# Transposing quantised rows by DMA instead of on TensorE, with the second product one tile later

### Which function is being tuned?

```python
x = x + cross_attention(layernorm(x), ctx, bias)            # 16 heads of 32, 77 keys, bias per head and row
xq = block_quant(layernorm(x))                              # blocks of 32: shared exponent, 3 mantissa bits
h  = gelu(einsum('bsk,nk->bsn', xq, block_quant(w_fc)) + b_fc)      # 512 -> 2048
hq = block_quant(h)
x  = x + einsum('bsk,nk->bsn', hq, block_quant(w_proj)) + b_proj    # 2048 -> 512

def block_quant(v):         # per block of 32 along the last axis
    e = floor(log2(max(max|v|, 2**-126)))
    return round(v / 2**(e - 3)) * 2**(e - 3)
```

### Which lines change?

SyncE issues a DMA transpose for each half of `hq`, from SBUF to `hq_t` in SBUF, for tiles 0 to 6. Tile 7 is transposed on TensorE as before. The second product of tile t-3, instead of t-2, stands in iteration t, behind the whole hidden product. GpSimd's quantisation waits for the landing of the transpose two tiles earlier. Result and store move one tile later, and ScalarE's copies stay for tile 7 alone.

```diff
+            def transpose_hidden(t):
+                at_least(sp, d_done, t - 1)
+                for hf in range(2):
+                    sp.wait_ge(hq_ready, 4 * t + 2 * hf + 2)
+                    sp.dma_start_transpose(hq_t[:, t % 2, hf * (FC // 2):(hf + 1) * (FC // 2), :],
+                                           hq[:, t % 2, hf * (F // 2):(hf + 1) * (F // 2)]
+                                           ).then_inc(hq_t_landed[t % 2][hf], 16)
...
+            sp.wait_ge(t2_done, G * TILES)
+            for t in range(TILES - 1):
+                transpose_hidden(t)
+                if t >= 3:
+                    store(t - 3)
+            for t in range(TILES - 4, TILES):
+                store(t)
...
             def quantize_hidden(t):
-                at_least(pool, t4_done, 2 * (t - 1))
+                if t >= 2:
+                    for hf in range(2):
+                        pool.wait_ge(hq_t_landed[t % 2][hf], 16 * (t // 2))
...
             def constants_h(t):
                 dve.wait_ge(h_exp, t + 1)
+                at_least(dve, hq_ready, 4 * (t - 1))
...
-                if 3 <= t < TILES:
-                    result(t - 3)
+                if 4 <= t <= TILES:
+                    result(t - 4)
...
             def second_product(t, hf):
...
-                pe.wait_ge(hq_t_ready, 2 * t + hf + 1)
+                if t < TILES - 1:
+                    pe.wait_ge(hq_t_landed[t % 2][hf], 16 * (t // 2 + 1))
+                else:
+                    pe.wait_ge(hq_t_ready, hf + 1)
...
+            for t in range(1, TILES):
+                pe.wait_ge(xq_t_ready, t + 1)
+                hidden(t, 0)
+                hidden(t, 1)
+                if t == 1:
+                    project_upper(TILES - 1)
+                    project_lower(TILES - 1)
+                    transpose_xq(t + 1)
+                    pe.wait_ge(wchunk_out, 2 * WCHUNKS)
+                hidden(t, 2)
+                hidden(t, 3)
                 if 1 < t < TILES - 1:
                     transpose_xq(t + 1)
+                if t >= 3:
+                    second_product(t - 3, 0)
+                    second_product(t - 3, 1)
+            for t in range(TILES - 3, TILES - 1):
+                second_product(t, 0)
+                second_product(t, 1)
+            for hf in range(2):
+                transpose_hq(TILES - 1, hf)
+            for hf in range(2):
+                second_product(TILES - 1, hf)
```

More of the change, by code:

```diff
@@ L205, in xattn_ffn @@
         hq_ready, t4_done, hq_t_ready = sem("hq_ready"), sem("t4_done"), sem("hq_t_ready")
+        hq_t_landed = [[sem(f"hq_t_landed{i}_{hf}") for hf in range(2)] for i in range(2)]
         d_done, y_ready, y_stored = sem("d_done"), sem("y_ready"), sem("y_stored")
@@ L301, in _, with store @@
                 load_chunk(t)
-            for t in range(TILES):
+            def transpose_hidden(t):
[5 more added lines that the diff above has]
+                                           ).then_inc(hq_t_landed[t % 2][hf], 16)
+            def store(t):
                 sp.wait_ge(y_ready, t + 1)
                 sp.dma_start(out[t * P:(t + 1) * P, :], x_all[:, t, :]).then_inc(y_stored, 16)
+            sp.wait_ge(t2_done, G * TILES)
[5 more added lines that the diff above has]
+                store(t)
             sp.wait_ge(y_stored, 16 * TILES)
@@ L502, in evacuate_hq @@
             def evacuate_hq(t, hf):
-                act.wait_ge(t4_done, 2 * t + hf + 1)
+                act.wait_ge(t4_done, hf + 1)
                 at_least(act, d_done, t - 1)
@@ L576, in _ @@
                     normalize2(2)
-            for t in range(1, TILES + 2):
+            for t in range(1, TILES):
                 if t + 2 < TILES:
                     normalize2(t + 2)
[L580 to L592, removed]
+                gelu(t, 0)
+                gelu(t, 1)
+                if t + 1 < TILES:
+                    evacuate_xq(t + 1)
+                gelu(t, 2)
+                gelu(t, 3)
+            for hf in range(2):
+                evacuate_hq(TILES - 1, hf)
         @block.vector
@@ L837, in _ @@
             moments2(TILES - 2)
-            for t in range(1, TILES + 3):
+            for t in range(1, TILES + 4):
                 prep = t + 2 < TILES
@@ L868, in _ @@
                     sums_x(t + 2)
-                if t >= TILES:
-                    result(t - 3)
+                if t > TILES:
+                    result(t - 4)
         @block.tensor
@@ L991, in transpose_hq @@
                 pe.wait_ge(hq_ready, 4 * t + 2 * hf + 2)
-                at_least(pe, hq_t_ready, 2 * (t - 1) + hf + 1)
                 for i in range(FC // 2):
```

### What did one profiled run look like?

One profiled execution on the slowest core, in us unless ns is written; L12 is line 12 of the kernel. 1 busy time (PEld: TensorE's weight loads), 2 busy tenths in 40 slices (PEclk: granted clock), 3 DMA queues, 4 the chain that ended last, 5 costly groups with the idle time before them and its releaser, 6 DMA issues.

```text
span 213.2 us, 4365 instructions; the slowest of 8 cores (208.7 to 213.2 us)
## 1 busy us (share of the span) xinstructions
PE 196.5 (92%) x1257; PEld 143.7 (67%) x1272; DVE 158.9 (75%) x248; ACT 123.2 (58%) x274; POOL 154.3 (72%) x141
## 2 busy tenths in 40 slices
PE   5479999988899999999999989999999999999884
PEld 5369867877678986989898848665454545545441
DVE  2599267798843949889798967979998897754841
ACT  0062523799818727788998968637454845347430
POOL 2398304797926768979897918596999999979550
PEclk9855599999999999999999999999999999999999
DMA  6999997137227071654600000000010101101021
GB/s 132 262 311 331 299 302 224 26 123 228 87 59 259 2 274 46 225 198 157 250 3 2 2 3 0 0 0 3 2 51 3 51 0 52 49 0 49 0 93 60
DMA packets 10048, 22.47 MB, mean 105 GB/s; under 512 B 1718, under 2 KB 2858, under 8 KB 9514
## 3 DMA queue, kind: packets, MB, share of 16 engines
q1 hardware_dynamic: 9834, 22.11, 32.1%
q0 software_dynamic: 192, 0.08, 0.2%
HBM read 19.91 MB, written 2.12 MB: 103 GB/s over the span
## 4 chain that ended last, share of the span: by engine, by line
PE 61%; POOL 9%; DVE 9%; issue 8%; DMA 6%; ACT 4%; SPq 1%; DVEq 0%; ACTq 0%; POOLq 0%
PE psum L986 13%; PE psum L1005 11%; POOL hid L337 3%; POOL hq L340 3%; PE psum L984 3%; PE psum L1021 3%; PE psum L933 3%; PE psum L995 3%; DMA hid<-w_proj 3%; PE psum L887 3%; PE psum L890 3%; PE psum L894 3%; DMA x_all<-x 3%; PE psum L922 2%; ACT prob L453 2%
## 5 line engine op out<-in xcount | busy, mean ns | idle before, releaser
L337 POOL TENSOR_TENSOR hid<-hid,hmag 128x2048 f32<-128x2048 f32 x8 | 29.2, 3651 | 15.0 <-DVE hmag L687 15.0
L453 ACT ACTIVATE prob<-prob,nmx 128x77 f32<-128x77 f32 x128 | 34.6, 351 | 2.1 <-DVE nmx L647 2.1
L986 PE MATMUL psum<-wfc_t,xn 128*128 128x512 bf16 x127 | 32.6, 379 | 0.1
L505 ACT COPY prob<-psum 128x1024 bf16<-128x1024 bf16 x16 | 16.1, 1013 | 24.4 <-PE psum L995 24.4
L340 POOL TENSOR_TENSOR hq<-hid,hmag 128x2048 bf16<-128x2048 f32 x8 | 29.2, 3649 | 1.1
L1005 PE MATMUL psum<-wpj_t,prob 128*128 128x512 bf16 x126 | 29.0, 379 | 0.4
L421 POOL TENSOR_TENSOR hq<-hid,hmag 128x512 bf16<-128x512 f32 x24 | 27.0, 1152 | 2.1 <-DVE hid L740 2.1
L677 DVE TENSOR_REDUCE ham<-hid 128x32 f32<-128x1024 f32 x16 | 19.1, 1211 | 3.7 <-DMA hid<-w_proj 3.7
L986 PEld LDWEIGHTS psum<-wfc_t,xn 128*128 128x128 bf16 x128 | 12.5, 98 | 13.8
L1005 PEld LDWEIGHTS psum<-wpj_t,prob 128*128 128x128 bf16 x128 | 12.2, 98 | 14.0 <-issue 1.3
L933 PE MATMUL psum<-pairs 124*128 124x66 f32 (+1 forms) x160 | 20.7, 272 | 0.9 <-DVE xn_lo L615 0.8
(11 more groups left out here) (113 smaller groups left out, 451.5 us busy)
## 6 DMA issues: line engine op xcount, KB each, us to landing
bias_in<-bias SPq DMA_DIRECT2D x8, 616.0 KB, 7.7
hid<-w_fc SPq DMA_DIRECT2D x4, 1024.0 KB, 11.4
hid<-w_proj SPq DMA_DIRECT2D x4, 1024.0 KB, 6.0
x_all<-x SPq DMA_DIRECT2D x8, 256.0 KB, 7.7
out<-x_all SPq DMA_DIRECT2D x8, 256.0 KB, 2.0
wfc_t<-wk SPq DMA_DIRECT2D x1, 1024.0 KB, 8.0
wpj_t<-wq SPq DMA_DIRECT2D x2, 512.0 KB, 10.1
wfc_t<-wv SPq DMA_DIRECT2D x1, 1024.0 KB, 12.5
```

What stands on the lines that cost most here:

```text
L337: nc.gpsimd.tensor_tensor(w, w, magic, ALU.add).then_inc(wchunk_sum, 1)
L453: last = nc.scalar.activation(part, part, ACT.Exp, bias=nmx[:, t % 2, h:h + 1])
L505: nc.scalar.copy(hq_t[:, t % 2, hf * (FC // 2):(hf + 1) * (FC // 2), :].rearrange("p a b -> p (a b)"), bank[T4_BANK + hf].bitcast(BF16)).t ...
L986: last = nc.tensor.matmul(bank[k], xq_t[:, t % 2, c, :], wfc_t[:, c, k * D:(k + 1) * D], start=False, stop=c == DC - 1)
```

### How long did it take before?

| | |
|---|---|
| time, median of 3 runs | 214.51 us |
| profiled execution | 214.81 us |
| its span on the slowest core, 0 | 213.2 us (cores 208.7 to 213.2) |
| busy: TensorE / VectorE / GpSimd / ScalarE | 92% / 75% / 72% / 58% |
| transposes of `hq` from 145 us on, L995 | 118 of 128x128, 9.0 us busy |
| copies of them, ScalarE L505 | 16, 16.1 us busy |
| second product, L1005 | 126 matmuls, 29.0 us busy |
| subtraction on GpSimd, L421 | 28 from 145 us on, 31.5 us busy |

### What did the forecast say?

The prediction took TensorE as the limit at 9.1 us per tile, with GpSimd next at 8.6. It summed 214.5 - 2.5 (earlier last quantisation) + 1 (the end) = 213 us, between 209 and 228.

### Did it help?

New time over old: 0.9882, so faster.

The changed kernel takes 211.75 us (median) against 214.56 us before: 2.8 us less. The ratio of the undisturbed executions, without one of 238.69 us before the change, is 0.9882, 95% interval 0.9862 to 0.9902: 1.2% faster. The profiled execution spans 210.9 us on its slowest core, core 1; before it was 213.2 us on core 0. Rows are of the slowest core of their run where no other is named. TensorE is busy 192.5 us (196.5 before), ScalarE 110.9 (123.2), VectorE 163.7 (158.9), GpSimd 153.5 (154.3).

A forecast was written before the change was run, and what follows sets the result against it.

The forecast's parts named there:

- TensorE falls from 9.1 to 8.2 us per tile: From about 150 us on, moving two transposes of 0.45 us per tile to the DMA queue shortens TensorE's tile.
- GpSimd takes over at 8.6 us: In the steady tiles GpSimd's 8.6 us of work becomes the limit; 0.3 to 0.5 us gained per tile, 2 to 3 in all.
- ScalarE's copies aren't the limit and count only at the last tile: ScalarE loses two evacuations per tile; this counts only at the last tile, where Gelu no longer stands behind them.
- The last quantisation ends about 2.5 us earlier: At the end of GpSimd's work, the last quantisation, ending at 205.5 us before, comes about 2.5 us earlier.
- The end gives back 1 us: At the tail, tile 6's DMA transposes take 5 us; under 4 us the tail would keep its length, so 1 us lost.
- The sum, 213 us: Whole kernel: 214.5 us less 2.5 for the earlier last quantisation, plus 1 for the end.
- The strongest way to the other side: DMA transposes take about 10 us per tile, delaying products 6 and 7: about 219 us; slower by over 2% had chance 0.37.

### Why was the prediction right?

The main cause: TensorE set the pace of the feed-forward part, 9.1 us per tile, and the change took 0.9 us of transposes per tile from it. The kernel became 2.8 us faster (214.56 to 211.75 us); with as many transposes put back on TensorE, beside those of the DMA, it took 215.15 us. The gain is no larger because GpSimd, at 8.5 us per tile, is the next limit: with one of its sums left out, the changed kernel took 209.54 us.

- *TensorE falls from 9.1 to 8.2 us per tile.* Its own work does: 8.21 us per tile on the two cores on which the granted clock had fallen for a while, so that it runs late and never waits for GpSimd. On the other six cores a tile takes it 8.5 us, since it waits for the rows that GpSimd quantises.
- *GpSimd takes over at 8.6 us, so a tile gains at most 0.3 to 0.5 us, over five or six tiles 2 to 3 us.* Right in the mechanism: 8.50 us per tile and no idle time in the steady tiles. Leaving out one of GpSimd's sums gave nothing before the change (214.25 us) and 2.2 us after it (209.54 us). The count of tiles was partly lucky. Up to tile 5 GpSimd is ahead by 1.0 us in all, 0.3 us in each of tiles 3 to 5 (its quantisation of tile 5 ends at 188.75 instead of 189.70 us). Tile 6 alone brings 1.4 us: GpSimd has no rows of a next tile to quantise any more and only 7.0 us of work, so before the change it waited 1.30 us there for the constants of a tile that TensorE handed on late.
- *ScalarE's copies aren't the limit and count only at the last tile.* Right in the first half: with copies of 1.0 us put back ahead of the Gelus the kernel took 211.14 us. At the last tile they lengthen GpSimd's wait by 0.3 us, and TensorE waits 0.4 us for GpSimd in place of 0.4 us for the first copy of tile 7, so there they don't show in the time either.
- *The last quantisation ends about 2.5 us earlier.* Too little: 205.47 to 201.93 us, 3.5 us. The quantisation of tile 6 ends at 195.7 instead of 198.0 us, which is what was forecast. The rest, 1.2 us, is the last tile, in which GpSimd waited 2.15 us for VectorE's sum before and two times 0.69 us after.
- *The end gives back 1 us, because the DMA transposes of tile 6 take about 5 us.* The size of 1 us held, the reason did not. Both halves land within 4.1 us, near the 5 us forecast, but product 6 doesn't wait for them: it starts at 198.85 us, when product 5 ends, in a chain without a gap. The first of them is issued at 195.10 us, when product 4 has ended (191.51 + 3.45 = 194.96) and its buffer is free; the prediction had it wait for GpSimd alone. What the end gives back comes from tile 7: its transposes, still on TensorE, now stand in one piece behind product 6, and the first copy is waited for; before, half of product 6 stood between them. From those transposes to the end of the last product it takes 204.05 + 3.63 - 202.30 = 5.4 us; before, from the second half's transposes at 205.72 to the last product's end at 206.54 + 3.47 = 210.01, 4.3 us. That is 1.1 us.
- *The sum, 213 us.* It forecast a gain of 1.5 us; 2.8 us were measured. The term that was mis-sized is the last quantisation, 2.5 for 3.5 us. With it, 3.5 less 1.1 is 2.4 us, near the 2.3 us between the spans (213.2 and 210.9); the profiled execution of the changed kernel took 212.42 us, a little over its median, and the medians are 2.8 us apart.
- *The strongest way to the other side, a transpose of 10 us per tile.* It did not come: 14 halves land in 2.8 us each in the median, and the second is issued before the first has landed. The Trainium skill, "VectorE: DVE Perf Modes", section "The three transpose paths", gives 1309 ns for one 128x128 block in bf16 by the DMA's crossbar; eight such blocks one after another would be 10.5 us, an estimate from that page. This trace disagrees with reading it as a price per block: all eight of a half are there in 2.8 us. "Advanced Engine Details and Errata" of the Trainium skill, section "X-Bar Transpose (TRN2)", says that transposing DMAs are as fast as plain ones, and the trace agrees roughly: 2.8 us, beside 2.3 us for a store of 256 KB.

The second part of the change, the product one tile later, brings nothing measurable: with the product back two tiles behind the kernel took 211.98 us. It spares TensorE a wait of 2.2 us for the last transposes by DMA, and costs one of 2.4 us in iteration 3, where the oldest product stands behind transposes whose rows GpSimd hasn't finished.

### What carries over to other kernels?

When two engines are each full to within a few per cent of a stage, work taken from the one that sets the pace is worth only the distance to the next: compare the sums per tile (here 9.1 and 8.5 us) before counting the freed time. To learn which of two engines is the limit, put the removed work back on one at a time, or take the same piece of work away before and after the change. And read the pace on more than the slowest core: the one that runs late can hide the wait that sets the others' pace (8.21 against 8.5 us per tile here). A transfer that nobody waited for did not show in the time here, but at the last tile each wait is bare: look there at what stands in front of the last product.

### What I had not expected of the hardware

A DMA transpose of 128x1024 bf16 from SBUF to SBUF lands in 2.8 us (14 of them, 2.8 to 4.3 us; 4.41 us for one in the kernel with the transposes put back), though its packets are small: the profile counts 24831 packets for 26.12 MB, before 10048 for 22.47 MB.

TensorE's granted clock can fall after a short wait. Per core of the changed kernel from 152 to 165 us (stretch, length, then busy time and instructions of TensorE, its weight load, VectorE, ScalarE and GpSimd, granted clock, DMA share, GB/s), cores 0 and 1:

```profile
152.00:165.00 13.00, 10.45 (x54) 4.71 (x53) 12.65 (x18) 3.84 (x7) 13.00 (x12) 1.00 0.32 71
...
152.00:165.00 13.00, 10.63 (x46) 4.58 (x45) 12.64 (x18) 3.81 (x7) 13.00 (x13) 0.87 0.33 61
```

On core 1 part of the stretch behind the wait of 2.4 us was granted the lower of the two levels, 1.2 instead of 2.4 GHz: sixteen matmuls of the second product take 4.62 us in the chain there and 3.45 us in the next tile. The span of core 0, at the full clock in this stretch, is 209.6 us against core 1's 210.9. With the product back two tiles behind, the clock fell on five of the eight cores behind the wait of 2.2 us, and the sixteen matmuls took 5.30 us on four of them. Why one core fell and the other did not after the same wait of 2.4 us, these runs do not show.
